# Layer 0's attention loop: two tiles of probabilities per transpose at a pitch of 64 columns, values block-wise over 128 rows, result picked from two blocks

## What was changed

The score tiles get a pitch of 64 columns, with eight columns of zeros behind each 56, written once by GpSimd. Two neighbouring tiles, 128 columns, are transposed at once: four transposes of 128x128 per batch in place of eight of 128x56, all into one bank, and alternate batches use alternate banks. ScalarE copies the bank in one operation of 128x512 in place of two of 56x512. The values of a batch lie in two blocks of rows, 0 to 55 and 64 to 119, with zeros beside each head's own columns, so that `weigh` streams 128 columns per group in place of 256, and `extract` reads two blocks of 56 columns in place of four. The copy of the values, made four times ahead of the loop, is split in four.

```diff
--- before.py
+++ after.py
@@ -117,6 +117,7 @@
     c = {}
     c["ident"] = np.eye(128)
     c["group_mask"] = ((p[:, None] % 32) // HD == np.arange(4)[None]).astype(np.float64)
+    c["half_mask"] = ((p[:, None] % 32) // HD % 2 == np.arange(2)[None]).astype(np.float64)
     r = np.arange(TP)
 
     ph = np.zeros((128, 2, 2, 128))
@@ -509,17 +510,19 @@
     ctx0 = room.take(CTX0)
     kvE = k.sb("kv0_rows", [128, STRIP_CTX, GROUPS0], scope=scope)
     qE = k.sb("q0_rows", [128, STRIP_TOK * GROUPS0 + GROUPS0], scope=scope)
-    val = k.val2[:, 0:B_ALL * D].rearrange("s (b h e) -> s b h e", b=B_ALL, h=HEADS)
+    PAIRS0 = HT // 2
+    val = k.val2[:, 0:B_ALL * D].rearrange("s (b n) -> s b n", b=B_ALL)
     later_parts = P.q_parts.rearrange("p i n -> p (i n)")
     ident16, causal16 = later_parts[:, 0:128], later_parts[:, 128:128 + S]
-    sc_rows = k.sb("scores0", [128, RING // 2, HT, S], scope=scope)
-    sc_late = k.xnT[:].rearrange("p (r t s) -> p r t s", t=HT, s=S)
-    sc = [sc_rows[:, n] for n in range(RING // 2)] + [sc_late[:, n] for n in range(RING // 2)]
-    pT = room.take(2 * HT * 128).rearrange("p (i t n) -> p i t n", i=2, t=HT)
+    pT = room.take(2 * PAIRS0 * 128).rearrange("p (i t n) -> p i t n", i=2, t=PAIRS0)
+    sc_row = k.sb("scores0", [128, HT * HALF_ROWS], scope=scope)
+    sc_homes = (sc_row[:], room.take(HT * HALF_ROWS), room.take(HT * HALF_ROWS), k.xnT[:, 0:HT * HALF_ROWS])
+    sc_wide = [z.rearrange("p (t s) -> p t s", t=HT) for z in sc_homes]
+    sc = [z[:, :, 0:S] for z in sc_wide]
     top = k.sb("top0", [128, 2, HT], scope=scope)
     inv = k.sb("inverse0", [128, 2, HT], scope=scope)
     sums = k.sb("sums0", [128, 2, HT], scope=scope)
-    ext = room.take(2 * 4 * S).rearrange("p (i h q) -> p i h q", i=2, h=4)
+    ext = room.take(2 * 2 * S).rearrange("p (i h q) -> p i h q", i=2, h=2)
     (w_in, ctx_in, const_ready, filled, turned, val_moved, s_done, max_done, shifted, exped, p_turned, p_moved,
      o_done, summed, inv_done, normed, extracted, att_moved, y_done, added, rows_zero) = (
         k.sem("l0a_" + n) for n in (
@@ -619,7 +622,8 @@
                     pe.wait_ge(val_moved, bl)
                 for h in range(HEADS):
                     at = (bl * HEADS + h) * POS + OFF0[h]
-                    ins = pe.matmul(ps[0:S, SIDE_BANK, h * STRIPS * HD:(h + 1) * STRIPS * HD],
+                    rows = slice(HALF_ROWS * (h // 2 % 2), HALF_ROWS * (h // 2 % 2) + S)
+                    ins = pe.matmul(ps[rows, SIDE_BANK, h * STRIPS * HD:(h + 1) * STRIPS * HD],
                                     v_rows[:, at:at + S], own_rows, start=True, stop=True)
                 ins.then_inc(turned, 1)
 
@@ -677,22 +681,21 @@
             def turn(b):
 
                 pe.wait_ge(normed, b + 1)
-                for a in range(2):
-                    if b >= 1:
-                        pe.wait_ge(p_moved, 2 * (b - 1) + a + 1)
-                    for t in range(4):
-                        ins = pe.transpose(ps[0:S, T_BANK + a, t * 128:(t + 1) * 128], sc[b % RING][:, 4 * a + t, :], k.ident)
-                    ins.then_inc(p_turned, 1)
+                if b >= 2:
+                    pe.wait_ge(p_moved, b - 1)
+                for g in range(PAIRS0):
+                    ins = pe.transpose(ps[:, T_BANK + b % 2, g * 128:(g + 1) * 128],
+                                       sc_wide[b % RING][:, 2 * g:2 * g + 2, :].rearrange("p t s -> p (t s)"), k.ident)
+                ins.then_inc(p_turned, 1)
 
             def weigh(b):
 
-                pe.wait_ge(p_moved, 2 * b + 2)
+                pe.wait_ge(p_moved, b + 1)
                 if b >= 2:
                     pe.wait_ge(att_moved, b - 1)
                 for g in range(GROUPS):
-                    ins = pe.matmul(ps[32 * g:32 * (g + 1), O_BANK + b % 2, 0:4 * HALF_ROWS],
-                                    val[:, b, 4 * g:4 * (g + 1), :].rearrange("s h e -> s (h e)"),
-                                    pT[:, b % 2, 2 * g:2 * g + 2, :].rearrange("s t n -> s (t n)"), start=True, stop=True)
+                    ins = pe.matmul(ps[32 * g:32 * (g + 1), O_BANK + b % 2, 0:2 * HALF_ROWS],
+                                    val[:, b, 32 * g:32 * (g + 1)], pT[:, b % 2, g, :], start=True, stop=True)
                 ins.then_inc(o_done, 1)
 
             def project(i):
@@ -772,10 +775,9 @@
 
                 if b >= 2:
                     act.wait_ge(o_done, b - 1)
-                for a in range(2):
-                    act.wait_ge(p_turned, 2 * b + a + 1)
-                    act.activation(pT[0:S, b % 2, 4 * a:4 * a + 4, :].rearrange("s t n -> s (t n)"),
-                                   ps[0:S, T_BANK + a, :], ACT.Copy).then_inc(p_moved, 1)
+                act.wait_ge(p_turned, b + 1)
+                act.activation(pT[:, b % 2].rearrange("s t n -> s (t n)"), ps[:, T_BANK + b % 2, :],
+                               ACT.Copy).then_inc(p_moved, 1)
 
             for i in range(B_ALL + TURN_LAG):
                 if i < B_ALL:
@@ -803,9 +805,13 @@
             def values_out(bl):
 
                 v.wait_ge(turned, bl + 1)
-                v.tensor_copy(val[0:S].rearrange("s (j l) h e -> s l h j e", l=STRIP_B)[:, bl],
-                              ps[0:S, SIDE_BANK, :].rearrange("s (h j e) -> s h j e", h=HEADS, j=STRIPS)
-                              ).then_inc(val_moved, 1)
+                for half in range(2):
+                    rows = slice(HALF_ROWS * half, HALF_ROWS * half + S)
+                    for c in range(2):
+                        ins = v.tensor_copy(
+                            val[rows].rearrange("s (j l) (g p c e) -> s l p c g j e", l=STRIP_B, p=2, c=2, e=HD)[:, bl, half, c],
+                            ps[rows, SIDE_BANK, :].rearrange("s (g p c j e) -> s p c g j e", p=2, c=2, j=STRIPS, e=HD)[:, half, c])
+                ins.then_inc(val_moved, 1)
 
             v.wait_ge(k.c_in, 16)
             W0.scales(v)
@@ -836,7 +842,7 @@
                 bank = ps[:, S_BANK + b % 2, 0:HT * S].rearrange("p (t s) -> p t s", s=S)
                 v.wait_ge(s_done, b + 1)
                 if b >= RING:
-                    v.wait_ge(p_turned, 2 * (b - RING + 1))
+                    v.wait_ge(p_turned, b - RING + 1)
                 v.tensor_reduce(top[:, b % 2, :], bank, X, ALU.max).then_inc(max_done, 1)
                 v.wait_ge(max_done, b + 1)
                 v.tensor_tensor(sc[b % RING], bank, top[:, b % 2, :].unsqueeze(2).to_broadcast([128, HT, S]),
@@ -854,8 +860,8 @@
             def extract(b):
 
                 v.wait_ge(o_done, b + 1)
-                v.tensor_tensor(ext[:, b % 2], ps[:, O_BANK + b % 2, 0:4 * HALF_ROWS].rearrange(
-                    "p (h q) -> p h q", q=HALF_ROWS)[:, :, 0:S], k.c["group_mask"].unsqueeze(2).to_broadcast([128, 4, S]),
+                v.tensor_tensor(ext[:, b % 2], ps[:, O_BANK + b % 2, 0:2 * HALF_ROWS].rearrange(
+                    "p (h q) -> p h q", q=HALF_ROWS)[:, :, 0:S], k.c["half_mask"].unsqueeze(2).to_broadcast([128, 2, S]),
                     ALU.mult).then_inc(extracted, 1)
                 v.wait_ge(extracted, b + 1)
                 v.tensor_reduce(k.attT[:, b * S:(b + 1) * S], ext[:, b % 2].rearrange("p h q -> p q h"), X,
@@ -902,6 +908,10 @@
             for t in range(PREP_STEPS):
                 P.pool(pool, 0, t)
             P.raw_masks(pool, 1, 1)
+            for z in sc_wide[0:RING - 1]:
+                pool.memset(z[:, :, S:], 0.0)
+            pool.wait_ge(filled, 3 * FILLS)
+            pool.memset(sc_wide[RING - 1][:, :, S:], 0.0)
             for i in range(B_ALL + NORM_LAG):
                 if 0 <= i - NORM_LAG < B_ALL:
                     norm(i - NORM_LAG)
```

## What the kernel has to compute

```python
def _L0_xattn_ref(q, k, v, Wq, Wk, Wv, Wp):
    ...
    Q = (q @ Wq).reshape(b, N_HEAD, sq, hd_k)
    K = (k @ Wk).reshape(b, N_HEAD, sk, hd_k)
    V = (v @ Wv).reshape(b, N_HEAD, sk, hd_v)
    wei = jnp.einsum('bhqd,bhkd->bhqk', Q, K)
    causal = jnp.arange(sq)[:, None] >= jnp.arange(sk)[None, :]
    wei = jnp.where(causal[None, None], wei, -jnp.inf)
    att = jnp.einsum('bhqk,bhkd->bhqd', jax.nn.softmax(wei, axis=-1), V)
    out = jnp.swapaxes(att, 1, 2).reshape(b, sq, D_V)
    return out @ Wp
...
x = x + jnp.tanh(g_xattn[0]) * _L0_xattn_ref(_layernorm(x, axis=-1), ctx_1024, ctx_1024, L0_xattn_Wq, ...)
```

## Where the time went without the edit

| what | before |
|---|---|
| time, median of 3 runs (range) | 526.53 us (525.71 to 527.96) |
| profiled execution, its own time | 526.55 us |
| its span on the slowest core, core 6 | 524.6 us |
| spans of the eight cores | 520.0 to 524.6 us |
| busy share of the span: PE, DVE, ACT, POOL | 84%, 75%, 54%, 36% |
| mean granted TensorE clock of core 6, whole span | 0.898 of 2.4 GHz |
| granted clock in each stretch from 44 to 130 us | 0.81 |
| loop of layer 0: first scores to last output projection | 54.9 to 126.6 us |
| VectorE busy from 75 to 90 us, from 90 to 105 us | 10.89 us, 14.30 us |

### Profiler output for the unedited kernel

One profiled execution on the slowest core, in us unless ns is written; L12 is line 12 of the kernel. 1 busy time (PEld: TensorE's weight loads), 2 busy tenths in 40 slices (PEclk: granted clock), 3 DMA queues, 4 the chain that ended last, 5 costly groups with the idle time before them and its releaser, 6 DMA issues. The chain is left out here.

```text
span 524.6 us, 10590 instructions; the slowest of 8 cores (520.0 to 524.6 us)
## 1 busy us (share of the span) xinstructions
PE 442.5 (84%) x4047; PEld 273.8 (52%) x4047; DVE 393.9 (75%) x891; ACT 280.7 (54%) x492; POOL 187.0 (36%) x210
## 2 busy tenths in 40 slices
PE   8899999997677788877857999997788778888865
PEld 3456766763233665754743677763445335454422
DVE  2675577977756887896776888745658999999954
ACT  3535334533625876873314779755437675546611
POOL 5317223721001632430001001005508899868810
PEclk9888888888877998898978799999889999999996
DMA  8701720084010054310999109500627260600000
GB/s 231 189 1 36 171 61 2 1 191 159 0 60 2 2 134 103 108 47 2 271 221 212 39 1 175 170 1 1 146 78 176 60 177 1 169 10 2 3 0 4
DMA packets 14397, 44.84 MB, mean 85 GB/s; under 512 B 2554, under 2 KB 2794, under 8 KB 14236
## 3 DMA queue, kind: packets, MB, share of 16 engines
q1 hardware_dynamic: 14348, 44.18, 33.8%
HBM read 25.10 MB, written 0.06 MB: 48 GB/s over the span
## 5 line engine op out<-in xcount | busy, mean ns | idle before, releaser
L333 PE MATMUL ps<-pick_rows 128*128 128x512 bf16 x175 | 54.0, 438 | 8.8 <-PEq L280 7.0
L2841 ACT ACTIVATE probs<-ps 125x896 f32<-125x896 f32 x48 | 43.9, 914 | 31.9 <-PE ps L2795 31.7
L2916 POOL TENSOR_TENSOR folded<-probs 125x448 f32<-125x448 f32 x48 | 54.6, 1137 | 7.4 <-ACT probs L2841 6.2
L2863 DVE TENSOR_REDUCE top<-ps 125x16 f32<-125x896 f32 x48 | 51.9, 1081 | 3.4 <-PE ps L2779 3.3
L2018 POOL TENSOR_SCALAR l2a_mask_T<-l2a_mask_T 125x672 f32<-125x672 int32 x2 | 3.8, 1893 | 88.4 <-DMA l2a_mask_T<-in_mask_T 44.3
L333 PEld LDWEIGHTS ps<-pick_rows 128*128 128x128 bf16 x175 | 18.3, 111 | 31.7 <-issue 22.5
L2795 PE MATMUL ps<-own_head,minus_top_T 128*128 128x448 bf16 x96 | 26.5, 357 | 7.5 <-ACT minus_top_T L2833 7.5
L1827 ACT ACTIVATE l1a_probs_T<-ps 125x448 f32<-125x448 f32 x48 | 23.1, 543 | 13.3 <-PE ps L1722 13.3
L412 ACT ACT_TABLE_LOAD x18 | 23.1, 1283 | 13.0 <-PEq L1664 10.4
L2875 DVE TENSOR_REDUCE sums<-folded 125x16 f32<-125x448 f32 x48 | 29.1, 607 | 0.3 <-POOL folded L2916 0.3
L2779 PEld LDWEIGHTS ps<-q_blocks,k_rows 128*128 128x128 bf16 x384 | 23.5, 98 | 10.1 <-issue 1.7
(11 more groups left out here) (415 smaller groups left out, 1118.9 us busy)
## 6 DMA issues: line engine op xcount, KB each, us to landing
k_rows<-parts_region SPq DMA_DIRECT2D x48, 187.5 KB, 11.4
k_rows<-k_parts SPq DMA_DIRECT2D x48, 187.5 KB, 3.7
side_rows<-in_fside SPq DMA_DIRECT2D x5, 656.2 KB, 22.6
parts_region<-in_ctxT SPq DMA_DIRECT2D x4, 750.0 KB, 5.8
experts<-in_experts SPq DMA_DIRECT2D x6, 384.0 KB, 6.4
side_rows<-in_fside SPq DMA_DIRECT2D x1, 1968.8 KB, 10.1
k_rows<-in_pack_l1a SPq DMA_DIRECT2D x2, 752.0 KB, 14.6
side_rows<-in_ctxT SPq DMA_DIRECT2D x2, 750.0 KB, 6.4
```

The lines of the kernel that those rows point to most:

```text
L333: pe.matmul(k.ps[:, bank, 0:512], table[:, 0:128], table[:, 0:512], start=True, stop=True)
L2841: act.activation(pr[:, m % RING, :].rearrange("p (a n) -> p a n", a=2), pair_of(m)[0:CH], ACT.Exp).then_inc(exped, 1)
L2863: v.tensor_reduce(top[:, m % FOLD_RING, :].rearrange("p (a h) -> p a h", a=2), pair_of(m)[0:CH].rearrange("p a (h q) -> p a h q", q=S), X, ...
L2916: pool.tensor_tensor(folded[:, m % FOLD_RING, :].rearrange("p (h q) -> p h q", h=HEADS), z[:, :, 0:S // 2], z[:, :, S // 2:S], ALU.add).th ...
```

## Forecast, written ahead of the run

TensorE's queue was taken to bound the loop. Plain iterations 3.4 us, projection iterations 3.6, VectorE-bound ones 1.0 and the drain 1.2 made 9.2 us; 7.5 were counted as arriving, so 519.0 us, range 515.0 to 524.0.

## Measured

Faster: a run takes 0.55% less time than it did.

| what | before | after |
|---|---|---|
| time, median of 11 runs | 526.67 us | 523.83 us |
| ratio after/before, 95% interval | | 0.9945 (0.9928 to 0.9961) |
| span of the slowest core, profiled execution | 524.6 us | 521.9 us (core 2) |
| mean granted clock, eight cores | 0.898 to 0.913 | 0.879 to 0.891 |

The kernel is faster by 0.55%, 2.9 us by the ratio (2.8 us by the medians), where 7.5 us were forecast. The time lies inside the stated range of 515 to 524 us, at its upper end, and the gain is less than half of the one forecast.

The account below looks back on a forecast made before the run.

Parts of the forecast that it names:

- the price of the clock inside the loop: Layer 0's loop: TensorE's durations were taken at a granted clock of 0.81, for the kernel after as well.
- the copies behind them: Ahead of the loop: the split copies of the values cost four times some 0.2 us, mostly hidden.
- TensorE's queue bounds the loop: Loop: TensorE's queue fills an iteration of 3.39 us almost without a gap; the change takes off 0.91 us per batch.
- The chain through GpSimd: Loop: scores through VectorE and GpSimd to transposes, about 3.3 us, limits a plain iteration to about 2.9 us, saving 0.46.
- The drain behind the last scores: Last two batches: transpose, copy (one operation in place of two) and product lie in series, giving 1.2 us.
- The extraction: Loop iterations near 90 to 105 us, VectorE busy: only the extraction saves, about 0.3 us each, 1.0 for three.
- The strongest way to the other side: Behind layer 0: 0.02 less granted clock over 395 us costs up to 9 us, giving 530 us; slower had chance 0.05.

## Looking back

### Why the prediction was wrong

The forecast was a gain of 7.5 us inside layer 0's loop; 2.9 us came. The step that failed is the price of the clock inside the loop. Another term, which the forecast had left out and which lies ahead of the loop, hid this miss.

**The main cause: the granted clock fell in the loop.** The forecast took TensorE's durations at a grant of 0.81 for the kernel after as well. With the change the grant fell to 0.50 in parts of the loop, as a mean 0.57 to 0.74 in four windows of core 2 from 62 to 120 us, where the kernel before had 0.81 in all. At 0.50 the weight loads of one batch's scores took 1.78 us in place of 1.15, and a plain iteration 4.01 us, in place of 3.39 before the change and of 2.93 on average after it while the grant was still 0.81. The loop took 70.9 us in place of 71.4. With two needless mask products per batch put where TensorE waits for GpSimd's rows, the grant stayed at 0.81, the loop took 65.8 us, and the kernel 517.47 us, 0.9801 of the kernel before (0.9756 to 0.9847), against 0.9945 (0.9928 to 0.9961) for the change alone. The difference of these ratios, 0.0144, is 7.6 us; by the medians of the cores 5.1 us of it lie in the loop and 1.9 us behind it.

**Where the gain came from.** The change also sends the turned values, ahead of the loop, to two blocks of rows in turns. Each of the four groups of products took 1.06 us of weight loads in place of 2.00, 3.8 us for the four, and the first scores came 4.5 us earlier. The forecast spoke only of the copies behind them. With that part alone in the kernel before, the ratio was 0.9946 (0.9923 to 0.9969), as for the whole change. With the heads sorted so that the blocks don't alternate, and all else of the change kept, it was 0.9989 (0.9963 to 1.0014). So the measured gain is that of the turned values, and the loop's own part is worth nothing that these runs can tell from zero.

**That the time lies in the stated range is luck.** From the first scores on, the kernel after is 1.6 us slower by the medians of the cores (0.5 us gained in the loop, 2.1 lost behind it). Without the 4.5 us ahead of the loop, which the forecast had not counted, the time would have been about 528 us, and with the heads sorted, which keeps 0.7 us of them, 0.9989 of the kernel before is 526.1 us: both lie outside the range.

**TensorE's queue bounds the loop: right before, and the sizes were near.** The forecast took 0.58 us off eight transposes and 0.33 off the product with the values. At a grant of 0.81 they lost 0.49 (1.17 to 0.68) and 0.26 (0.67 to 0.41), 0.75 us per batch in place of 0.91. For the transposes it set the duration of eight loads of 125 columns, 1.12 us, beside 1.17 us from start to start of eight of 56 columns; their duration, which is the like of it, was 0.93 us. At this ratio four wide transposes come to 0.70 us, and they took 0.68.

**The chain through GpSimd: right.** It was forecast that the transposes would come to wait for GpSimd, since only 0.19 us lay between them, and that a plain iteration would go to about 2.9 us as a mean of two. TensorE did wait there, on core 2 at 65.33 us for 0.66 us by its weight loads. The two plain iterations of cores 0 and 6 that ran wholly at 0.81 took 2.64 and 3.22 us, 2.93 on average. With the clock held and two products in the wait, an iteration takes 3.05 us.

**The drain behind the last scores: near, at the old grant.** A gain of 1.2 us was forecast for it. From the last product of the scores to the last output projection it was 10.3 us before, 9.5 to 10.1 us after, and 8.8 to 8.9 us with two products in the wait and the grant at 0.81.

**The extraction: mis-sized to the safe side.** About 0.3 us per batch were forecast; reading half as much, the multiplication took 0.22 us in place of 0.34 and the reduction 0.27 in place of 0.56, 0.41 us together.

**The strongest way to the other side: the right mechanism in the wrong place.** The clock was named, but behind the loop, as a matter of 0.02 over 395 us, and "slower" got a chance of one in twenty. The fall that cost the gain came inside the loop. Behind it 2.1 us were lost as well (398.7 in place of 396.6 us, medians of the cores), and the mean grant of the cores from 160 to 200 us was 0.80 in place of 0.89. But with the turned values alone that window had 0.81 too, and the stretch behind the loop took 397.0 us, so this grant doesn't account for the 2.1 us. With the two products in the wait the stretch took 396.8 us, and with the mask once more on the path, where the loop's grant fell as well, 396.9. What cost the 2.1 us stays open.

What makes the grant fall isn't settled. On core 2 it fell after a wait of TensorE for GpSimd, on core 7 in the midst of scores that had queued without one, and the kernel before kept 0.81 through a wait for GpSimd of 1.3 us near the end of its loop. The same 0.23 us of extra product per batch gave 521.39 us in the wait (ratio 0.9898) and 525.89 us on the path (0.9961), and in both cases the grant fell from 62 to 90 us. The Trainium skill, "TensorE: Matmul & The Clock Gate", Part 1, says that "the default state is throttled, and activity releases the throttle". The trace agrees in direction: the loop with less for TensorE to do was granted 0.57 to 0.74, the one with two more products 0.81.

### What to carry to other kernels

Where one engine is bound and the change takes work off it, read its granted clock before and after: here the durations at a grant of 0.81 didn't carry over to a loop with less for TensorE to do. A cheap test is to give the time back as needless dense products in the wait; if the kernel gets faster with more work and the grant holds (here from 0.9945 to 0.9801 of the time before, at 0.81), it was the clock. And cost every part of a diff, also the one that seems to be only a new layout: here it held all of the gain.

### What the runs showed of the hardware

Products of 56 output rows went almost twice as fast when the results alternated between rows 0 to 55 and rows 64 to 119: 32 weight loads in 1.06 us, with the same duration of each instruction (median 148 ns for a load and 228 ns for a product in both kernels). Sorted by block they took 1.78 us, all in one block 2.00 us. The Trainium skill, "TensorEngine Tiling (Array Packing)", Key Properties, says that different tiles can execute weight loads and matmuls in parallel; the runs agree, for two tiles of 64 columns whose outputs alternate after every second head.

A transpose of 128x128 in float32 took 0.17 us from start to start (four in 0.68 us, up to the next group), and one of 128x56 0.15 us (eight in 1.17 us), both at a grant of 0.81. So transposing two tiles at once cost a sixth more per instruction and needed half as many.
